# Layer tables normed on ScalarE, side work beside them in another order, and an attention pass with shorter lags

**Profile.** The page is one execution under the profiler, slowest core; times in us unless marked ns, Lnnn a source line. Parts: engine busy times, 40 slices in busy tenths (PEclk is TensorE's granted clock), DMA queues, the critical chain, the costliest instruction groups (busy, mean ns, idle before and its releaser), DMA issues. The chain is left out here.

```text
span 8837.8 us, 107233 instructions
## 1 busy us (share of the span) xinstructions
PE 5772.0 (65%) x19498; PEld 3541.5 (40%) x19498; DVE 5469.2 (62%) x11243; ACT 3126.2 (35%) x10689; POOL 4455.4 (50%) x4386
## 2 busy tenths in 40 slices
PE   5478705888888884464777777647556666566664
PEld 4333302444444442222444444336444444344443
DVE  8455594888778775355888898736445554333332
ACT  1001102666666652244778788634200000000000
POOL 0122103555555542322777777432377777577774
PEclk9878757999899886576889999879878888788887
DMA  2123404777677665523777776722234445444445
GB/s 78 29 63 148 137 0 153 226 217 218 216 220 221 213 186 179 157 87 132 237 243 243 242 243 234 180 80 70 68 116 143 141 142 132 94 127 137 137 136 92
DMA packets 483042, 1352.04 MB, mean 153 GB/s; under 512 B 128663, under 2 KB 223035, under 8 KB 482074
## 3 DMA queue, kind: packets, MB, share of 16 engines
q0 software_dynamic: 238272, 838.09, 33.0%
q1 hardware_dynamic: 210156, 443.65, 15.1%
q10 hardware_dynamic: 34316, 67.14, 2.3%
HBM read 1133.35 MB, written 546.45 MB: 190 GB/s over the span
## 5 line engine op out<-in xcount | busy, mean ns | idle before, releaser
L1162 POOL DMA_INDIRECT rows_e<-bundle,unit_src x1856 | 1767.0, 952 | 651.4 <-issue 539.9
L1183 PE MATMUL acc_e<-rows_e,hot_e 128*128 128x256 f32 x3712 | 1209.4, 474 | 901.7 <-DMA rows_e<-bundle,unit_src 722.8
L580 POOL DMA_INDIRECT rows_e<-table,unit_src x928 | 989.0, 1066 | 1361.8 <-PE acc_e L768 656.8
L768 PE MATMUL acc_e<-rows_e,hot_e 128*128 128x512 f32 (+1 forms) x3712 | 1421.1, 540 | 182.3 <-DVE sums_e L792 174.3
L939 POOL DMA_INDIRECT rows_e<-table,unit_src x928 | 1149.0, 1238 | 710.8 <-POOLq L237 311.1
L1183 PEld LDWEIGHTS acc_e<-rows_e,hot_e 128*128 128x128 f32 x3712 | 818.6, 235 | 1262.4 <-issue 559.1
L757 ACT ACTIVATE rows_e<-rows_e 128x64 f32<-128x64 f32 x4640 | 1119.0, 333 | 3.6
L768 PEld LDWEIGHTS acc_e<-rows_e,hot_e 128*128 128x128 f32 x3712 | 746.2, 207 | 788.5 <-issue 658.4
L1025 ACT ACTIVATE rows_e<-rows_e 128x64 f32<-128x64 f32 x3712 | 919.9, 333 | 3.8
L1192 DVE SCALAR_TENSOR_TENSOR sums_e<-sums_e,unit_keep,acc_e 128x256 f32<-128x256 f32 x928 | 442.7, 477 | 704.1 <-PE acc_e L1183 698.0
L2251 ACT ACTIVATE turned_f<-turn_f 128x512 f32<-128x512 f32 x98 | 58.5, 597 | 1885.1 <-PE turn_f L2249 1866.7
(11 more groups left out here) (439 smaller groups left out, 9071.0 us busy)
## 6 DMA issues: line engine op xcount, KB each, us to landing
bc<-bc_rows SPq DMA_DIRECT2D x226, 896.0 KB
summed<-sums_e SPq DMA_DIRECT2D x464, 390.0 KB
bundle<-sums_e SPq DMA_DIRECT2D x928, 128.0 KB
summed<-sums_e SPq DMA_DIRECT2D x464, 130.5 KB
given_f<-bundle ACTq DMA_DIRECT2D x98, 384.0 KB
rows_e<-table,unit_src POOLq DMA_INDIRECT x1856, 4.7
rows_e<-bundle,unit_src POOLq DMA_INDIRECT x1856, 2.8
summed<-zeros POOLq DMA_DIRECT2D x50, 390.0 KB, 22.8
```

The source lines that it names most:

```text
L580: pool.indirect_dma_start(self.rows[:, v, e, :], None, table, bass.IndirectOffsetOnAxis(unit_src[:, u, e:e + 1], 0)).then_inc(self.landed[ ...
L768: mm = pe.matmul(self.acc[:, v % 2, a0:a1], self.hot[:, v % self.SUMS, e, :], self.rows[:, v, e, a0:a1], start=(e == 0), stop=(e == 1))
L1162: pool.indirect_dma_start(self.rows[:, v, e, :], None, self.tab, bass.IndirectOffsetOnAxis(unit_src[:, u, e:e + 1], 0)).then_inc(self.land ...
L1183: mm = pe.matmul(self.acc[:, v % 2, 0:D], self.hot[:, v % self.SUMS, e, :], self.rows[:, v, e, :], start=(e == 0), stop=(e == 1))
```

**Old kernel.**

| what | value |
|---|---|
| median of three runs | 8837.55 us |
| the profiled execution: own time, span | 8839.85 us, 8837.8 us |
| PE, DVE, ACT, POOL busy | 65%, 62%, 35%, 50% of the span |
| mean granted TensorE clock | 0.827 |
| table stretch, 450 to 1430 us: PE, DVE busy; granted clock | 572.81 us, 594.64 us; 0.73 |
| in it: products of the tables (L1606), of the bias rows (L1609) | 360.2 us, 189.8 us |
| in it: scatter of the own scores (L420), first and last start | 469.5 us, 542.2 us |
| in it: clears issued by POOL (L1616, L1619) | 50 and 98, 0.54 us each |
| pass over the edges, 1430 to 3140 us: PE, DVE, ACT busy; DMA share | 1402.83 us, 1341.39 us, 1033.26 us; 0.71 |

**Computes.**

```python
def L0(h, src, dst):                           # 3 sub-layers l, 4 heads, 64 wide
    for l in range(3):
        hl = (h - mu) * rsqrt(var + eps) * gamma[l] + beta[l]     # by feature
        ft, res = hl @ W[l], hl @ res_W[l]
        s = leaky_relu((ft . attn_l)[dst] + (ft . attn_r)[src])
        alpha = segment_softmax(s, dst)        # less the maximum of the destination
        out += act[l](segment_sum(alpha * ft[src], dst) + res)
    return out
...
deg = segment_sum(1, src)                      # for the second layer
perm = argsort(deg + node_vec)
```

**Change tried.**

- `all_beside` issues the clears first and no longer waits for all engines after the counting. The generator is advanced three steps in a turn, not one; the counting has four buffers of one-hots, not two. The noise is loaded ahead of the weights. The wait of SP and DVE for the last rank is gone.
- The bias rows and the scaling of the weights by the norms are gone. ACT applies scale and shift to each block (six activations of 128x128); the table and the residual come out of one product of 512 columns for each sub-layer and half of the features, and are stored by SP behind a semaphore of their own. Only the score weights still get a scale and a bias.
- In `SegmentPass` the lags of weighing, summing, collecting and storing are one slot shorter; `mark`, `shrink` and `less` leave the chain of links; `copy` moves from ACT to DVE; `factor` and `subtract` move from slot 7 to slot 6, behind the product; DVE collects before it weighs.

```diff
-                self.hot_low = lsb(f"hot_low_{name}", [P, 2, QB, P], BF16)
-                self.hot_high = lsb(f"hot_high_{name}", [P, 2, QB, T], BF16)
+                self.hot_low = lsb(f"hot_low_{name}", [P, depth, QB, P], BF16)
+                self.hot_high = lsb(f"hot_high_{name}", [P, depth, QB, T], BF16)
...
+        def load_noise(noise):
+
+            chain.step(dve, lambda: dve.memset(noise[:, :], 0.0))
+            with nc.allow_non_contiguous_dma(reason="a vector by node onto the partitions"):
+                chain.dma(sp, lambda: sp.dma_start(noise[:, 0:T - 1], a["node_vec"][0:(T - 1) * P].rearrange("(t p) -> p t", p=P)),
+                          lambda: sp.dma_start(noise[0:TAIL, T - 1:T], a["node_vec"][(T - 1) * P:N].rearrange("(p o) -> p o", o=1)))
+
...
-                for e in (sp, dve):
-                    chain.wait(e)
...
-            WEIGH, SUM, COLLECT, STORE = 8, 9, 10, 12
+            WEIGH, SUM, COLLECT, STORE = 7, 8, 9, 11
             LINKS = ("add", "leaky", "turn", "forward", "backward", "ends", "take", "carry", "spread", "upto", "onward", "beyond",
-                     "first", "last", "drop", "mark", "columns", "shrink", "copy", "less", "max_first", "max_last", "factor",
-                     "back", "weights")
+                     "first", "last", "drop", "columns", "copy", "max_first", "max_last", "factor", "back", "weights")
 
...
             def mark_first(self, i, g):
-                self.linked(dve, i, g, "mark")
+                dve.wait_ge(self.s_link, (i * self.GROUPS + g) * len(self.LINKS) + 1)
                 dve.tensor_scalar(self.mark[:, :], iota[0:1, :], first_rel[:, ds(i * RING + g * self.Q, 1)], None,
-                                  ALU.is_equal).then_inc(self.s_link, 1)
+                                  ALU.is_equal).then_inc(self.s_mark, 1)
 
...
             def shrink(self, i, g):
-                self.linked(act, i, g, "shrink")
-                act.activation(self.drop[:, :], self.drop[:, :], ACT.Exp).then_inc(self.s_link, 1)
+                act.wait_ge(self.s_link, (i * self.GROUPS + g) * len(self.LINKS) + self.LINKS.index("drop") + 1)
+                act.activation(self.drop[:, :], self.drop[:, :], ACT.Exp).then_inc(self.s_shrink, 1)
+
+            def less_one(self, i, g):
+                dve.wait_ge(self.s_shrink, i * self.GROUPS + g + 1)
+                dve.tensor_scalar(self.drop[:, :], self.drop[:, :], -1.0, None, ALU.add).then_inc(self.s_mark, 1)
 
             def copy_columns(self, i, g):
-                self.linked(act, i, g, "copy")
-                act.activation(self.cols[:, :], self.col_ps, ACT.Copy).then_inc(self.s_link, 1)
-
-            def less_one(self, i, g):
-                self.linked(dve, i, g, "less")
-                dve.tensor_scalar(self.drop[:, :], self.drop[:, :], -1.0, None, ALU.add).then_inc(self.s_link, 1)
+                self.linked(dve, i, g, "copy")
+                dve.tensor_copy(self.cols[:, :], self.col_ps).then_inc(self.s_link, 1)
 
...
                 self.linked(pe, i, g, "factor")
+                pe.wait_ge(self.s_mark, 2 * (i * self.GROUPS + g) + 2)
                 pe.matmul(self.keep_ps, self.mark[:, :], self.drop[:, :], start=True, stop=True).then_inc(self.s_link, 1)
...
-                if j == 6 and live:
-                    self.less_one(i, g)
                 self.behind(self.one_hot, self.WEIGH, i, v, edge)
                 if j == 3 and live:
                     self.leaky(i, g)
@@ -831,27 +829,25 @@
                     self.first_top(i, g)
                     self.last_top(i, g)
                     self.find_drop(i, g)
+                self.behind(self.collect, self.COLLECT, i, v, edge)
+                if j == 4 and live:
                     self.mark_first(i, g)
+                if j == 6 and live:
+                    self.copy_columns(i, g)
+                    self.raise_ends(i, g)
+                    self.less_one(i, g)
                 self.behind(self.weigh, self.WEIGH, i, v, edge)
-                if j == 6 and live:
-                    self.raise_ends(i, g)
-                self.behind(self.collect, self.COLLECT, i, v, edge)
 
             def act_slot(self, i, v, edge=None):
                 g, j = v // self.Q, v % self.Q
-                if j == 6 and edge != "last":
-                    self.copy_columns(i, g)
+                if j == 7 and edge != "last":
+                    self.weights(i, g)
                 self.behind(self.weigh_rest, self.WEIGH, i, v, edge)
                 if j == 5 and edge != "last":
                     self.shrink(i, g)
-                if j == 7 and edge != "last":
-                    self.weights(i, g)
 
             def pe_slot(self, i, v, edge=None):
                 g, j = v // self.Q, v % self.Q
-                if j == 7 and edge != "last":
-                    self.factor(i, g)
-                    self.subtract(i, g)
                 self.behind(self.sum_rows, self.SUM, i, v, edge)
                 if edge != "last":
                     if j == 3:
@@ -860,6 +856,9 @@
                         self.find_ends(i, g)
                     elif j == 5:
                         self.columns(i, g)
+                    elif j == 6:
+                        self.factor(i, g)
+                        self.subtract(i, g)
 
...
-            wt_b = lsb("wt_b", [P, 2, NW])
             ws_b = lsb("ws_b", [P, 2 * L * H])
+            scale, shift = lsb("scale", [P, 2, L]), lsb("shift", [P, 2, L])
+            noise = lsb("noise", [P, T])
+            load_noise(noise)
...
-                for l in range(L):
-                    chain.step(pe, *[lambda c=c, k=k: pe.matmul(bias_ps[:, k, 0:D], shift_w[:, c, l, :],
-                                                                wt[:, c, k, l * D:(l + 1) * D], start=(c == 0), stop=(c == 1))
-                                     for k in range(2) for c in range(2)])
-                    chain.step(dve, lambda: dve.tensor_copy(wt_b[:, :, l * D:(l + 1) * D], bias_ps[:, :, 0:D]))
-                    chain.apart(*[(dve, lambda c=c: dve.tensor_scalar(
-                        wt[:, c, :, l * D:(l + 1) * D], wt[:, c, :, l * D:(l + 1) * D], scale[:, c, l:l + 1], None, ALU.mult))
-                        for c in range(2)])
-
                 for k in range(2):
-                    for c in range(3):
-                        w_, to_ = (wt[:, c, 0, :], ws[:, c, :]) if c < 2 else (wt_b[:, 0, :], ws_b[:, :])
-                        chain.step(dve, lambda: dve.tensor_tensor(prod[:, :], w_, att[:, k, :], ALU.mult))
+                    for c in range(2):
+                        chain.step(dve, lambda: dve.tensor_tensor(prod[:, :], wt[:, c, 0, :], att[:, k, :], ALU.mult))
                         chain.step(dve, lambda: dve.tensor_reduce(
-                            to_[:, k * L * H:(k + 1) * L * H], prod[:, :].rearrange("p (h d) -> p h d", d=DH), AX, ALU.add))
+                            ws[:, c, k * L * H:(k + 1) * L * H], prod[:, :].rearrange("p (h d) -> p h d", d=DH), AX, ALU.add))
+                by_layer = lambda v: v.rearrange("p (k l h) -> p l k h", k=2, l=L)
+                chain.step(pe, *[lambda c=c, l=l: pe.matmul(bias_ps[:, l, :, :], shift_w[:, c, l, :], by_layer(ws[:, c, :])[:, l, :, :],
+                                                            start=(c == 0), stop=(c == 1)) for l in range(L) for c in range(2)])
+                chain.step(dve, lambda: dve.tensor_copy(by_layer(ws_b[:, :]), bias_ps[:, :, :, :]))
+                chain.apart(*[(dve, lambda c=c, l=l: dve.tensor_scalar(
+                    by_layer(ws[:, c, :])[:, l, :, :], by_layer(ws[:, c, :])[:, l, :, :], scale[:, c, l:l + 1], None, ALU.mult))
+                    for l in range(L) for c in range(2)])
                 settle()
 
...
-                orow = isb("orow", [P, 2, NW])
-                tab_ps = ips("tab_ps", [P, 2, 1024])
+                orow = isb("orow", [P, 2, 2, NW])
+                hn = isb("hn", [P, 2, L, 2, P])
+                tab_ps = ips("tab_ps", [P, 2, L, 2, D])
                 own_ps = ips("own_ps0", [P, 4, P])
                 count_ps = ips("counts_src", [P, T])
                 pair = [lanes[0], lanes[2]]
 
+                row_stored, rows_stored = [sem(f"row_stored_{k}") for k in range(2)], [0, 0]
+
                 def table_stage(ch, k, b, m):
-                    for q, to in enumerate((table[:, 0:NW], residual)):
-                        yield ch.step(pe, *[f for c0, c1 in ((0, 512), (512, NW)) for f in
-                                            [lambda c=c, c0=c0, c1=c1: pe.matmul(
-                                                tab_ps[:, k, c0:c1], hT[:, c, b * P:(b + 1) * P], wt[:, c, q, c0:c1],
-                                                start=(c == 0), stop=False) for c in range(2)] +
-                                            [lambda c0=c0, c1=c1: pe.matmul(tab_ps[:, k, c0:c1], ones[0:1, :], wt_b[0:1, q, c0:c1],
```

(59 more changed lines are left out.)

**Effect.** Change in run time: -4.1%.

The changed kernel takes 8478.96 us (median of 8 runs, 8469.22 to 8499.15) against 8837.08 us before (8 runs): a ratio of 0.9593, 95% interval 0.9579 to 0.9607, or 358 us less. The profiled execution took 8473.47 us, its span is 8471.6 us, its mean granted clock 0.844 (0.827 before).

A forecast was written before the change was run, and what follows sets the result against it. A serial path of draws, clears and ranks, not PE, was taken to end the table stretch: +80 - 30 - 113 - 70, about -130 us. With 85 us from the pass, 8620 us was predicted, range 8530 to 8730.

The forecast's parts named there:

- the pass over the edges: Pass from 1430 to 3290 us, 58 groups of about 31 us: 1.5 us of a group expected, 85 us in all.
- summing one slot earlier: In the pass: frees the ring one slot (3.9 us) sooner; DVE waited for gathered rows 2.9 us in a group.
- a busy share of 80%: In the pass: PE and DVE are both about 80% busy, so no more than 1.5 us of a group.
- The links: In the pass: the mark, for which PE waits 1.4 us in a group, leaves the path; no separate gain given.
- The way to lose: Pass: weights due within one slot, some 4 us more wait a group (+230 us), end near 8950 us; slower 0.04.
- The table stretch: From 450 to 1430 us: a serial path of draws, clears and ranks sets the end, not PE; about -130 us.
- clears first delay the draws by 80 us: Table stretch: 148 clear issues of about 0.54 us come first and delay the draws by some 80 us.
- the shorter setup of the weights: Before the draws: its saving is paid for by the earlier load of the noise, so no term in the sum.
- draws and counting 30 us shorter: Table stretch: perhaps 260 us instead of 290, as PE has no bias products and the counts have four buffers.
- the gap between last scan and first rank: Table stretch: the gap of 148 us falls to some 35, a term of -113 us.
- tables behind the ranks: End of the table stretch: 70 us of tables held back behind the ranks vanish.
- The removed wait, 70 us: Table stretch: SP no longer waits for the last rank mid-list; the 70 us of tables behind the ranks vanish.

**Why the prediction was right in its direction and wrong in its size.**

The kernel was forecast at 8620 us, 217 less, in a range of 8530 to 8730; it took 8479, 358 less. The main cause of the miss is the pass over the edges: 192 us less where 85 were forecast.

- **The pass: one cause named rightly, its size at half.** The forecast said that summing one slot earlier refills the ring of 16 buffers sooner and ends VectorE's wait for gathered rows. That is shown: with each gather of the changed kernel held for one unit more, and nothing else changed, 135 of the 192 us came back (1801.6 us from first to last gather, against 1666.9 after the change and 1858.8 before), and with only the lags of weighing, summing, collecting and storing put back to their old length, 131 us. The forecast took 1.5 us of a group of 8 units, as "PE and DVE are both about 80% busy, so no more". The group became 3.3 us shorter (192 us over 58 groups), 2.3 us of it by the ring. TensorE's idle time did fall by 94 us, 1.6 us a group, close to the 1.5 of the forecast. But its busy time fell by 98 us as well, with the same products.
- **The step that failed: a busy share of 80% was taken as a bound.** The products themselves got shorter, a 512-column one from 671 to 618 ns in the mean, as the granted clock went from 0.90 to 0.96 over the pass. That this follows from the wait is shown too: with the gathers held for one unit more, the same products kept TensorE busy 72 us longer, at a clock of 0.93. A busy share measured at a lowered clock is no floor. For VectorE 80% was no bound either: its busy time stayed at 1455 and 1449 us, and its idle time fell from 404 to 218. The recurring wait for rows alone was 2.6 us a group (the 2.9 of the forecast holds the 22 us at the start of the pass), and nearly all of it could be had. Windows of 4 us show where the clock fell before the change, behind TensorE's idle stretches:

```profile
2028.00:2032.00 4.00, 2.78 (x8) 1.32 (x8) 3.50 (x12) 0.00 (x0) 2.46 (x3) 1.00 0.64 167
2032.00:2036.00 4.00, 2.50 (x7) 1.42 (x8) 3.96 (x8) 3.28 (x15) 1.43 (x2) 0.64 0.77 212
2036.00:2040.00 4.00, 4.00 (x9) 2.02 (x7) 2.77 (x5) 1.87 (x8) 0.20 (x1) 0.50 0.08 34
...
2052.00:2056.00 4.00, 2.80 (x10) 1.31 (x8) 1.74 (x4) 4.00 (x18) 3.09 (x4) 1.00 0.92 318
2056.00:2060.00 4.00, 2.65 (x3) 1.17 (x4) 4.00 (x7) 0.08 (x1) 1.03 (x2) 0.63 0.94 321
```

  In the columns, PE's busy time follows the length of the stretch, and the clock third from the end: 1.00 is the level of 2.4 GHz, 0.50 that of 1.2. TensorE idles for 1.2 and 1.5 us in the first two rows and its clock goes down to 0.64 and 0.50; it idles for 1.2 and 1.35 us in the last two, about the wait for gathered rows, and the clock goes down to 0.63. Not every idle stretch had this after it: one group earlier TensorE idled for 1.7 us of 2020 to 2024, about the same wait, and the next 8 us were at 1.00. After the change the recurring wait for rows is gone, and in stretches of 29 us, about one group each, the clock is touched only in every other one:

```profile
2000.00:2029.00 29.00, 25.19 (x86) 14.18 (x87) 26.26 (x49) 19.74 (x82) 19.64 (x17) 1.00 0.79 254
2029.00:2058.00 29.00, 25.61 (x84) 14.06 (x82) 25.01 (x43) 19.74 (x82) 16.62 (x17) 0.94 0.77 235
2058.00:2087.00 29.00, 25.25 (x86) 14.14 (x87) 26.36 (x49) 19.75 (x82) 19.07 (x16) 1.00 0.79 248
2087.00:2116.00 29.00, 25.68 (x83) 14.03 (x82) 25.05 (x43) 19.75 (x82) 18.48 (x17) 0.94 0.77 236
```

  The Trainium skill, "TensorE: Matmul & The Clock Gate", in the section "A second HAM failure mode: psum-queue depth-cycling" (HAM is its name for what sets the clock), tells of a kernel whose short idles between groups of products send the clock down and up again, while the median product stays that of the full clock. This trace agrees: the median of all the products that sum rows (both shapes) is 592 ns before and after, and only the mean tells.
- **The links.** The forecast let the mark leave TensorE's path and gave it no price of its own. It did leave: the wait ahead of `columns`, the product behind it, fell from 1.4 to 0.6 us a group. Links and order together are worth the 61 us that were left with the old lags put back; how they divide was not tried.
- **The way to lose did not come.** It was that the weights, due within one slot, would hold VectorE and TensorE for 4 us a group. Putting the lags back gave the same pass (1797.5 us) as holding the gathers with the short lags (1801.6), so the shorter way for the weights costs nothing that can be seen.
- **The table stretch: the path was right, its terms were off against each other.** It was forecast that a serial chain of draws, keys and ranks sets the end, not TensorE's tables. Shown: with the bias products put back into the changed kernel, only 31 us of the stretch's 157 came back, and TensorE still ended 2 us ahead of the ranks; with the wait for the last rank alone taken from the kernel before, it ended 197 us ahead of them. The terms: clears first delay the draws by 80 us (the scans start 74 us later: the clears cost 87, and 12.5 come back by the shorter setup of the weights, which the forecast had put at nothing as paid for by the load of the noise); draws and counting 30 us shorter (measured 76: scans over 214 us, not 290); the gap between last scan and first rank 113 shorter (measured 87: store and load of the keys still took 38 us of the 61); tables behind the ranks 70 (measured 68). In all -157 where -130 was forecast. What made the scans faster is not shown: with the bias products back they took 223 us and with the clears late 215, so the one accounts for 9 us and the other for none; three steps in a turn, four buffers of one-hots and the dropped wait of all engines were not tried one by one. The same holds for the gap: for 78 of its 87 us, the last transposes are done 21 us behind the last scan where they had been done 99 behind it, and with the clears late it is 21 as well.
- **The removed wait, 70 us.** Right: taken away alone from the kernel before it gave 73 us. Left in the changed kernel it costs 222: with three steps in a turn it stands ahead of more of the tables, which end 219 us behind the ranks there and ended 70 behind them before.
- **Not foreseen: one part of the change costs time.** The forecast charged the early clears with 80 us and, having read that late ones fill the DMA engines between last scan and first rank, took 113 us off that gap. With the clears put back behind the draws, the kernel took 8429.9 us, 49 less than as changed: VectorE then waits for the keys 35 us longer, but the draws start 87 us earlier. The 87 us are more than 148 issues of 0.54 us. GpSimd issued 113 clears, stood still for 32 us, and issued the other 35; the first scatter of the draws followed 111 us behind the first clear. What it stood for the profile does not name. Its issues, with start, length, count and, in brackets, idle time before:

```profile
443.74 26.58 POOL L1621 DMA_DIRECT2D summed<-zeros  x50 [3.29 <-POOLq L237]
470.31 33.78 POOL L1624 DMA_DIRECT2D bundle<-zeros  x63
536.25 18.60 POOL L1624 DMA_DIRECT2D bundle<-zeros  x35 [32.16 <-issue]
```

So the cause of the measured outcome: 192 us come from the pass over the edges, 135 of them from one slot more for the ring's gathers. On TensorE, 98 of the 192 are busy time that the clock gave back; as no run held the clock fixed, how much of the pass would have been gained without it is open. 157 us come from the table stretch. There the removed wait gave 73 us by itself, the norms by ScalarE are worth 31 in the changed order, and the rest lies with the order and the pace of the side work, not taken apart further, in which the early clears lose some 50. These parts were measured beside different neighbours (222 us for the same wait in the changed order), so they need not add up.

**What to carry to other kernels.**

When a stall that recurs in every group is taken away, price it twice: the idle time, and the clock that the idle time had cost the products behind it; compare the mean with the median of a product to see whether there is such a cost. In a ring, one slot less between gather and sum can be worth more than all changes to the links together (here 131 us against 61): look at what the gather waits for, and whether its landing is what holds the first reader of the group. Bulk transfers without a reader nearby should be issued behind the first transfers of the critical chain, and a wait at the end of a side chain must not stand in the middle of another stage's queue.

**What the runs showed of the hardware that was not expected.**

Beside 148 clears (50 of 390 KB and 98 of 128 KB, 33 MB), a store of 24.5 KB, made of some 6300 packets of about 4 bytes, took 59.5 us against 25.9 without them. The Trainium skill, "DMA: Bandwidth & Descriptors", in "Queues, rings and completion order", says that each DMA engine takes turns between the queues that have work, a packet at a time. This case agrees: in 805 to 820 us of the kernel with the clears late, the queue of the clears (q0) and that of the store (q1) moved 1740 packets each, one 5.25 MB and the other 0.01 (packets, MB, share of the engines):

```profile
q0 software_dynamic: 1740, 5.25, 97.8%
q1 hardware_dynamic: 1740, 0.01, 7.1%
```

After 113 clears in a row GpSimd issued none for 31 to 37 us, in the kernel before (34.6), after the change (32.2), with the bias products put back (31.2) and with the clears late (37.0). What it waited for is not shown.
